# Attention and feed-forward layer on eight cores: first loads in halves on two queues, the 16-bit p made by GpSimd

## The chip, the cores and the metric

One Trainium2 chip; the same program runs on all 8 of its cores, each with one batch entry. The metric is device time in microseconds (us) of the slowest core. A core has TensorE (PE), VectorE (DVE), ScalarE (ACT), GpSimd (POOL) and SyncE (SP); "SPq" and "POOLq" in the rows are the instruction queues of SP and POOL when they issue transfers.

## What is computed

```python
xn = _layernorm(x, axis=-1)
# attention
logp = jax.nn.log_softmax(xn, axis=-1)
p = jnp.exp(logp)
neg_ent = jnp.sum(p * logp, axis=-1)
cross = jnp.einsum('bid,bjd->bij', p, logp)
kl = neg_ent[:, :, None] - cross
attn = jax.nn.softmax(-kl, axis=-1)
out = jnp.einsum('bij,bjd->bid', attn, xn)
# feed-forward, weights scaled by 1/127
h = jax.nn.silu(gate) * up
x = x + out + jnp.einsum('bsh,dh->bsd', h, wd)
```

x is 2048 x 1024 in fp32 per core, the hidden size 3072. Terms that are constant over j drop out of the softmax, so the scores are p times xn transposed, less the log-sum-exp of row j.

## The kernel before

**Tiles.** The 2048 tokens are 16 tiles of 128 rows (`NT`). Four phases follow one another on TensorE: scores for all tiles, attention output (L349 to L353), then six blocks of gate/up (L376, L390) and down projection (L426). The change is in the first, the *front*, and in the last stores.

**The front, tile by tile.** For tile t, VectorE's `stats(t)` takes mean and variance of x(t) in two halves and aggregates them (L532, L536, L539); ScalarE makes the reciprocal standard deviation (L463, L466); VectorE's `neg_mean_rstd(t)` multiplies it with the mean (L544). Then two things start from x(t): ScalarE's `exp_tile(t)` writes exp(xn) in fp32 with its sum (L474, the sum read out by a second instruction), and GpSimd writes xn in bf16 to `xntok` (L278). VectorE's `p_tok(t)` takes the reciprocal of the sum (L551) and writes p = exp(xn)/sum in bf16 to `ptile`, which has two slots (L558).

**Transposing.** Scores need p and xn with the features on partitions. p(0) to p(7) are transposed by TensorE in eight 128x128 pieces (L311) and evacuated by VectorE's `evac_pT(t)` (L565); p(8) to p(15) by a transposing DMA of SP (L253). xn is transposed by SP's DMA for all tiles (L259). TensorE's score units (L326) take a tile j of xnT and two or four tiles t of pT; `score_units` says which unit runs in which stage k, at most ten quarters of a unit in a stage; ScalarE evacuates each with exp (L492).

**What sets the order.** Nothing is scheduled at run time: each engine runs the list that its block writes, in order, and waits on semaphores. One stage k on VectorE is `p_tok(k-1)`, `neg_mean_rstd(k)`, `stats(k+1)`, `evac_pT(k-1)`. On ScalarE it is `rstd(k)`, half of the score evacuations, `exp_tile(k)`, `neg_lse(k-1)`, the other half. On TensorE, half of the score units, `transp_p(k-1)`, the other half. On SP, the transposing DMA of p(k-1) (for k over 8), that of xn(k), and `load_x(k+4)`. GpSimd has xn(0) to xn(15), after a load of the 128x128 identity that TensorE's transposes read.

**Loads and stores.** SP loads x(0) in two halves (L238), then x(1), x(2) once x(0) is in, x(3) once x(1) is in (L246), and further tiles one per stage. At the end SP stores each finished tile (L266); the last tile is finished in three column chunks of 512, 256 and 256 (`LAST`), stored one after the other (L269).

Of the kernel before, what the change touches and what calls it, by code (L numbers as in the profile page):

```python
# [12 lines left out]
ALU = mybir.AluOpType  # L13

T = 2048
D = 1024
H = 3072
NT = T // 128
NDC = D // 128
HBLK = 4  # L20
NBLK = H // 128 // HBLK
# [9 lines left out]
LAST = [(0, 512, 6), (512, 256, 7), (768, 256, 0)]  # L31

EARLY = 8
# [53 lines left out]
def build_nc():  # L87
# [9 lines left out]
    id_hbm = nc.dram_tensor("ident", [128, 128], BF16, kind="ExternalInput").ap()  # L97
# [5 lines left out]
    with contextlib.ExitStack() as ctx:  # L103
# [3 lines left out]
        def sem(name):  # L107
            return ctx.enter_context(nc.semaphore(name))
# [25 lines left out]

        s_id = sem("ident_in")
        s_x0 = [sem("x_in0_half%d" % h) for h in range(2)]
        s_x = [sem("x_in%d" % t) for t in range(NT)]
        s_xnTd = [sem("xnT_in%d" % t) for t in range(NT)]
        s_pTd = [sem("pT_in%d" % t) for t in range(NT)]  # L140
# [6 lines left out]
        s_mv = sem("meanvar")  # L147
        s_nmr = sem("neg_mean_rstd")
        s_rs = sem("recip_sum")
        s_pc = sem("p_tok")  # L150
        s_pTe = sem("pT_ev")
        s_rec = sem("att_rec")
        s_ate = sem("att_ev")
# [1 line left out]
        s_acc = sem("out_acc")  # L155

        s_xnc = sem("xn_tok")

        s_lnv = sem("lnvar")
        s_rstd = sem("rstd")  # L160
# [13 lines left out]
        def xs(t):  # L174
            return x_sb[:, t * D:(t + 1) * D]
# [29 lines left out]
        def e32_sl(t):  # L205
            return scr[:, (t % 2) * D:(t % 2 + 1) * D]

        def p_sl(t, c0, n):
            o = (t % 2) * D + c0
            return ptile[:, o:o + n]  # L210
# [22 lines left out]

        @block.sync
        def _(sy):
            for h in range(2):
                c = slice(h * 512, h * 512 + 512)
                sy.dma_start(out=xs(0)[:, c],  # L238
                             in_=x_r[:, 0, c]).then_inc(s_x0[h], 16)
            def load_x(t):  # L240

                if t == 2:
                    sy.wait_ge(s_x0[1], 16)
                elif t > 2:
                    sy.wait_ge(s_x[t - 2], 16)
                sy.dma_start(out=xs(t), in_=x_r[:, t, :]).then_inc(s_x[t], 16)  # L246

            for t in range(1, 4):
                load_x(t)
            for k in range(NT + 1):  # L250
                if k > EARLY:
                    sy.wait_ge(s_pc, k)
                    sy.dma_start(  # L253
                        out=dc_view(pT_gu[:, :], k - 1),
                        in_=p_sl(k - 1, 0, D),
                        transpose=True).then_inc(s_pTd[k - 1], 16)
                if k < NT:
                    sy.wait_ge(s_xnc, k + 1)
                    sy.dma_start(  # L259
                        out=dc_view(xnT[:, :], k), in_=xtok_sl(k, 0, D),  # L260
                        transpose=True).then_inc(s_xnTd[k], 16)
                if k + 4 < NT:
                    load_x(k + 4)
            for tt in range(NT - 1):
                sy.wait_ge(s_acc, (NBLK - 1) * NT + tt + 1)
                sy.dma_start(out=o_r[:, tt, :], in_=xs(tt)).then_inc(s_out, 16)  # L266
            for i, (c0, n, _bk) in enumerate(LAST):
                sy.wait_ge(s_acc, NBLK * NT + i)
                sy.dma_start(out=o_r[:, NT - 1, c0:c0 + n],  # L269
                             in_=xs(NT - 1)[:, c0:c0 + n]).then_inc(s_out, 16)  # L270
            sy.wait_ge(s_out, (NT - 1 + len(LAST)) * 16)

        @block.gpsimd
        def _(g):
            g.dma_start(out=sb_id[:, :], in_=id_hbm[:, :]).then_inc(s_id, 16)
            for t in range(NT):
                g.wait_ge(s_nmr, t + 1)
                g.tensor_scalar(  # L278
                    out=xtok_sl(t, 0, D), in0=xs(t),
                    scalar1=st_rstd[:, t:t + 1], scalar2=st_nmr[:, t:t + 1],  # L280
                    op0=ALU.mult, op1=ALU.add).then_inc(s_xnc, 1)
            for b in range(NBLK):
                o = (b % 2) * 8192
                rows = slice(b * 128, (b + 1) * 128)
                if b < 2:

                    g.wait_ge(s_m1, len(UNITS))
                else:
                    g.wait_ge(s_m3, (b - 1) * NPASS)
                g.dma_start(out=pT_gu[:, o:o + 4096],  # L290
                            in_=wg_hbm[rows, :]).then_inc(s_gu[b % 2], 16)
                g.dma_start(out=pT_gu[:, o + 4096:o + 8192],
                            in_=wu_hbm[rows, :]).then_inc(s_gu[b % 2], 16)
                if b < 2:

                    g.wait_ge(s_att, NT)
                else:
                    g.wait_ge(s_m5, (b - 1) * NT)
                o = HBLK * T + (b % 2) * HBLK * D
                g.dma_start(out=ex_hd[:, o:o + HBLK * D],  # L300
                            in_=wd_hbm[rows, :]).then_inc(s_wd[b % 2], 16)
# [158 lines left out]
        def _(a):  # L460
# [23 lines left out]
            def evac_score(n):  # L484
# [4 lines left out]
                if sg >= 2 and j == 0:  # L489
# [3 lines left out]
                             bank(SCORE_BANK[n], nt * 128), AF.Exp,  # L493
                             bias=st_nls[:, j:j + 1]).then_inc(s_m1e, 1)

            a.wait_ge(s_const, 1)

            a.activation(st_warm[:, :], st_eps[:, :], AF.Ln,
# [19 lines left out]
            for idx in range(NBLK * NPASS):  # L518
                a.wait_ge(s_m3, idx + 1)
                if idx >= 2:  # L520
                    a.wait_ge(s_hact, idx - 1)
                a.activation(e32_sl(idx), unit2((2 * idx) % 4),  # L522
                             AF.Silu, scale=S127).then_inc(s_silu, 1)

        @block.vector
        def _(v):
            def stats(t):
                qb = (t % 2) * 12
                v.wait_ge(s_x[t] if t else s_x0[0], 16)
                if t >= 2:  # L530
                    v.wait_ge(s_mv, t - 1)
                v.bn_stats(st_bn[:, qb:qb + 6],  # L532
                           xs(t)[:, 0:512]).then_inc(s_bn, 1)
                if t == 0:
                    v.wait_ge(s_x0[1], 16)
                v.bn_stats(st_bn[:, qb + 6:qb + 12],  # L536
                           xs(t)[:, 512:1024]).then_inc(s_bn, 1)
                v.wait_ge(s_bn, 2 * t + 2)
                v.bn_aggr(st_mv[:, 2 * t: 2 * t + 2],  # L539
                          st_bn[:, qb:qb + 12]).then_inc(s_mv, 1)  # L540
# [5 lines left out]
                    scalar=-1.0, in1=st_rstd[:, t:t + 1],  # L546
                    op0=ALU.mult, op1=ALU.mult).then_inc(s_nmr, 1)

            def p_tok(t):
                v.wait_ge(s_exp, t + 1)  # L550
                v.reciprocal(st_rs[:, t:t + 1],  # L551
                             st_s[:, t:t + 1]).then_inc(s_rs, 1)
                v.wait_ge(s_rs, t + 1)
                if 2 <= t < EARLY + 2:
                    v.wait_ge(s_pTr, t - 1)
                elif t >= EARLY + 2:
                    v.wait_ge(s_pTd[t - 2], 16)
                v.tensor_scalar(  # L558
                    out=p_sl(t, 0, D), in0=e32_sl(t),
                    scalar1=st_rs[:, t:t + 1], scalar2=None,  # L560
                    op0=ALU.mult).then_inc(s_pc, 1)

            def evac_pT(t):
                v.wait_ge(s_pTr, t + 1)
# [27 lines left out]
            stats(0)  # L592
            for k in range(NT + 1):
                if k >= 1:
                    p_tok(k - 1)
                if k < NT:
                    neg_mean_rstd(k)
                if k + 1 < NT:
                    stats(k + 1)
                if 1 <= k <= EARLY:  # L600
                    evac_pT(k - 1)
# [59 lines left out]
```

## Time and profile before

| what | us |
|---|---|
| median of 3 runs | 751.5 (750.95 to 751.76) |
| the profiled execution's own time | 751.83 |
| its span, slowest core (core 7) | 750.3 |
| spans of the other cores | 748.4 to 750.0 |
| TensorE busy | 728.5 (97%) |
| VectorE busy | 243.6 (32%) |
| ScalarE busy | 124.5 (17%) |
| GpSimd busy | 29.6 (4%) |

The busy times are those of one core, the slowest. The matmuls are pipelined and their ends are modelled, so a busy TensorE isn't one at its peak; the chain of waits says which instruction held up which. The granted TensorE clock is 0.998 to 1.000 on all cores. p(t), xn(t), transposes(t) and so on name tile t's instructions in the text.

### The profile page before, as it was taken

The page shows a single profiled execution, that of the slowest core. Times are in us where ns is not written, and L with a number is a line of the kernel's source. Part 1 is how long each engine was busy: PE and PEld are TensorE (multiplying, and loading weights), DVE is VectorE, ACT ScalarE, POOL GpSimd, SP SyncE. Part 2 cuts the span into 40 slices and gives each one's busy share as a digit, 9 for nine tenths or more (in the row PEclk, how much of TensorE's full clock was granted, in tenths as well). Part 3 has the DMA queues.
Part 4 walks back from the last instruction along what each step waited for, and adds up shares of the span by engine and source line. Part 5 has one row for each costly group of instructions (what it writes and reads, how often), then busy time and mean ns, then how long its engine had stood idle before and what let it go on. Part 6 is the DMA issues. An engine that isn't in the chain of part 4 may idle for free.

```text
span 750.3 us, 9241 instructions; the slowest of 8 cores (748.4 to 750.3 us)
## 1 busy us (share of the span) xinstructions
PE 728.5 (97%) x3716; PEld 362.5 (48%) x3716; DVE 243.6 (32%) x300; ACT 124.5 (17%) x203; POOL 29.6 (4%) x39
## 2 busy tenths in 40 slices
PE   1999999999999999999999999999999999999997
PEld 1664664664666444444444444444444444444443
DVE  5853020020122111551137211741146112731155
ACT  4776104104100111001110111001110111001100
POOL 2321000000000100000000000000000000000000
PEclk9999999999999999999999999999999999999999
DMA  8998000000700670720034300730052300000047
GB/s 205 226 203 155 1 1 0 2 0 1 105 9 2 100 124 1 110 42 17 1 50 62 57 0 1 112 58 0 1 76 40 54 1 0 1 1 1 0 167 281
DMA packets 33049, 42.56 MB, mean 57 GB/s; under 512 B 26208, under 2 KB 26464, under 8 KB 30704
## 3 DMA queue, kind: packets, MB, share of 16 engines
q0 software_dynamic: 2624, 18.91, 16.8%
q1 hardware_dynamic: 30384, 23.07, 13.0%
q8 instruction: 30, 0.49, 0.3%
q14 instruction: 11, 0.09, 0.1%
HBM read 46.17 MB, written 8.39 MB: 73 GB/s over the span
## 4 chain that ended last, share of the span: by engine, by line
PE 96%; DVE 1%; DMA 1%; issue 1%; SPq 0%; DVEq 0%
PE ps L376 22%; PE ps L390 22%; PE ps L426 22%; PE ps L326 15%; PE ps L353 5%; PE ps L349 5%; PE ps L351 5%; DMA x_sb<-x 1%; PE ps L311 0%; DVE st_bn L532 0%; DVE st_bn L536 0%; PE ps L416 0%; DVE ptile L558 0%; SPq L238 0%; DVE st_rs L551 0%
## 5 line engine op out<-in xcount | busy, mean ns | idle before, releaser
L376 PE MATMUL ps<-xnT,pT_gu 128*128 128x512 bf16 x768 | 173.6, 379 | 0.0
L390 PE MATMUL ps<-xnT,pT_gu 128*128 128x512 bf16 x768 | 173.6, 379 | 0.0
L426 PE MATMUL ps<-ex_hd 128*128 128x512 bf16 x760 | 165.0, 379 | 0.0
L614 DVE TENSOR_TENSOR ex_hd<-scr,ps 128x1024 bf16<-128x1024 f32 x48 | 58.6, 1221 | 279.9 <-ACT scr L522 279.9
L620 DVE SCALAR_TENSOR_TENSOR x_sb<-ps,x_sb 128x1024 f32<-128x1024 f32 x95 | 115.7, 1223 | 41.4 <-PE ps L426 41.4
L390 PEld LDWEIGHTS ps<-xnT,pT_gu 128*128 128x128 bf16 x768 | 75.2, 98 | 90.6
L376 PEld LDWEIGHTS ps<-xnT,pT_gu 128*128 128x128 bf16 x768 | 75.1, 98 | 90.5
L522 ACT ACTIVATE scr<-ps 128x1024 f32<-128x1024 f32 x48 | 49.2, 1024 | 413.4 <-PE ps L390 413.4
L426 PEld LDWEIGHTS ps<-ex_hd 128*128 128x128 bf16 x760 | 74.4, 98 | 89.7
L326 PE MATMUL ps<-pT_gu,xnT 128*128 128x512 bf16 (+1 forms) x576 | 114.0, 360 | 0.1
L326 PEld LDWEIGHTS ps<-pT_gu,xnT 128*128 128x128 bf16 x576 | 56.9, 99 | 54.7 <-issue 0.6
L353 PE MATMUL ps<-xntok,ex_hd 128*128 128x341 bf16 x256 | 78.9, 308 | 0.0
L349 PE MATMUL ps<-xntok,ex_hd 128*128 128x342 bf16 x256 | 78.9, 308 | 0.0
L351 PE MATMUL ps<-xntok,ex_hd 128*128 128x342 bf16 x256 | 78.9, 308 | 0.0
L492 ACT ACTIVATE ex_hd<-ps,st_nls 128x512 bf16<-128x512 f32 (+1 forms) x72 | 45.0, 638 | 100.6 <-PE ps L326 100.5
L572 DVE RECIPROCAL recd<-ps 128x1 f32<-128x1 f32 x16 | 2.7, 168 | 156.4 <-PE ps L353 156.4
L351 PEld LDWEIGHTS ps<-xntok,ex_hd 128*128 128x128 bf16 x256 | 24.9, 97 | 12.9
L349 PEld LDWEIGHTS ps<-xntok,ex_hd 128*128 128x128 bf16 x256 | 24.9, 97 | 12.9
L353 PEld LDWEIGHTS ps<-xntok,ex_hd 128*128 128x128 bf16 x256 | 24.9, 97 | 12.7
L311 PE MATMUL ps<-sb_id,ptile 128*128 128x128 bf16 x64 | 6.5, 262 | 16.5 <-DVE ptile L558 16.5
L474 ACT ACTIVATE scr<-x_sb,st_nmr,st_rstd 128x1024 f32<-128x1024 f32 x16 | 19.8, 1238 | 9.2 <-DVE st_nmr L544 9.2
L278 POOL TENSOR_SCALAR xntok<-x_sb,st_rstd,st_nmr 128x1024 bf16<-128x1024 f32 x16 | 19.1, 1194 | 43.6 <-DVE st_nmr L544 43.6
(30 smaller groups left out, 108.9 us busy)
## 6 DMA issues: line engine op xcount, KB each, us to landing
x_sb<-x SPq DMA_DIRECT2D x15, 512.0 KB, 5.3
o<-x_sb SPq DMA_DIRECT2D x15, 512.0 KB, 2.9
pT_gu<-wg POOLq DMA_DIRECT2D x6, 1024.0 KB, 10.7
pT_gu<-wu POOLq DMA_DIRECT2D x6, 1024.0 KB, 16.3
ex_hd<-wd POOLq DMA_DIRECT2D x6, 1024.0 KB, 10.0
x_sb<-x SPq DMA_DIRECT2D x2, 256.0 KB, 2.8
xnT<-xntok SPq DMA_TRANSPOSE x16, 4.4
o<-x_sb SPq DMA_DIRECT2D x1, 256.0 KB, 3.6
```

Source lines behind the costliest of these rows:

```text
L326: ins = te.matmul(bank(SCORE_BANK[n], nt * 128), xnT_sl(dc, j * 128, 128), pT_sl(dc, t0 * 128, nt * 128), start=(dc == 0), stop=(dc == NDC ...
L349: te.matmul(bank(bk, C3), lhsT, xtok_sl(j, 0, C3), start=st_, stop=sp_)
L351: te.matmul(bank(bk + 1, C3), lhsT, xtok_sl(j, C3, C3), start=st_, stop=sp_)
L353: ins = te.matmul(bank(bk + 2, C3 - 1), lhsT, xtok_sl(j, 2 * C3, C3 - 1), start=st_, stop=sp_)
L376: te.matmul(gate[:, q * 512:(q + 1) * 512], wg_sl(b, dc, hcb), xnT_sl(dc, th * 1024 + q * 512, 512), start=(dc == 0), stop=(dc == NDC - 1))
L390: ins = te.matmul(up[:, q * 512:(q + 1) * 512], wu_sl(b, dc, hcb), xnT_sl(dc, th * 1024 + q * 512, 512), start=(dc == 0), stop=(dc == NDC ...
L426: ins = te.matmul(out[:, q * 512:(q + 1) * 512], hact_sl(hcb, tt * 128, 128), wd_sl(b, hcb, q * 512, 512), start=(hcb == 0), stop=(hcb == ...
L474: a.activation(e32_sl(t), xs(t), AF.Exp, bias=st_nmr[:, t:t + 1], scale=st_rstd[:, t:t + 1], accum_out=st_s[:, t:t + 1]).then_inc(s_exp, 1)
L492: a.activation(ex_sl(sg, j, t0 % 4 * 128, nt * 128), bank(SCORE_BANK[n], nt * 128), AF.Exp, bias=st_nls[:, j:j + 1]).then_inc(s_m1e, 1)
L522: a.activation(e32_sl(idx), unit2((2 * idx) % 4), AF.Silu, scale=S127).then_inc(s_silu, 1)
L614: v.tensor_tensor(out=hact_sl(hcb, th * 1024, 1024), in0=e32_sl(idx), in1=unit2((2 * idx + 1) % 4), op=ALU.mult).then_inc(s_hact, 1)
L620: v.scalar_tensor_tensor(out=xs(tt), in0=unit2(tt % 4), scalar=S127SQ, in1=xs(tt), op0=ALU.mult, op1=ALU.add).then_inc(s_acc, 1)
```

## The change

The first four half loads, x(0) and x(1) by columns 0 to 511 and 512 to 1023, are issued by SP (first halves) and ScalarE (second halves); x(2) follows on SP without a wait, then the identity, which GpSimd loaded before; x(3) and x(4) wait for x(0) and x(1), and later tiles are loaded one stage earlier. `p_tok` is split: VectorE keeps the reciprocal (`recip_sum`), GpSimd multiplies, with a second operation that adds 0.0, ahead of its xn of the next tile. The middle chunk of the last tile's output is stored by ScalarE's queue.

```diff
@@ sync
-            for h in range(2):
-                c = slice(h * 512, h * 512 + 512)
-                sy.dma_start(out=xs(0)[:, c],
-                             in_=x_r[:, 0, c]).then_inc(s_x0[h], 16)
+            for t in range(2):
+                sy.dma_start(out=xs(t)[:, 0:512],
+                             in_=x_r[:, t, 0:512]).then_inc(s_xh[t][0], 16)
...
-                if t == 2:
-                    sy.wait_ge(s_x0[1], 16)
-                elif t > 2:
-                    sy.wait_ge(s_x[t - 2], 16)
+                if t == 3 or t == 4:
+                    sy.wait_ge(s_xh[t - 3][0], 16)
+                    sy.wait_ge(s_xh[t - 3][1], 16)
+                elif t > 4:
+                    sy.wait_ge(s_x[t - 3], 16)
...
-            for t in range(1, 4):
+            load_x(2)
+            sy.dma_start(out=sb_id[:, :], in_=id_hbm[:, :]).then_inc(s_id, 16)
+            for t in range(3, 5):
                 load_x(t)
...
-                if k + 4 < NT:
-                    load_x(k + 4)
+                if k + 5 < NT:
+                    load_x(k + 5)
...
-            for i, (c0, n, _bk) in enumerate(LAST):
+            for i in (0, 2):
+                c0, n, _bk = LAST[i]
@@ gpsimd
-            g.dma_start(out=sb_id[:, :], in_=id_hbm[:, :]).then_inc(s_id, 16)
-            for t in range(NT):
+            def xn_tok(t):
                 g.wait_ge(s_nmr, t + 1)
...
+            def p_tok(t):
+                g.wait_ge(s_rs, t + 1)
+                if 2 <= t < EARLY + 2:
+                    g.wait_ge(s_pTr, t - 1)
+                elif t >= EARLY + 2:
+                    g.wait_ge(s_pTd[t - 2], 16)
+                g.tensor_scalar(
+                    out=p_sl(t, 0, D), in0=e32_sl(t),
+                    scalar1=st_rs[:, t:t + 1], scalar2=0.0,
+                    op0=ALU.mult, op1=ALU.add).then_inc(s_pc, 1)
+
+            for k in range(NT + 1):
+                if k >= 1:
+                    p_tok(k - 1)
+                if k < NT:
+                    xn_tok(k)
@@ scalar, ahead of everything, and at the end
+            for t in range(2):
+                a.dma_start(out=xs(t)[:, 512:1024],
+                            in_=x_r[:, t, 512:1024]).then_inc(s_xh[t][1], 16)
...
+            c0, n, _bk = LAST[1]
+            a.wait_ge(s_acc, NBLK * NT + 1)
+            a.dma_start(out=o_r[:, NT - 1, c0:c0 + n],
+                        in_=xs(NT - 1)[:, c0:c0 + n]).then_inc(s_out, 16)
@@ vector
-            def p_tok(t):
+            def recip_sum(t):
                 v.wait_ge(s_exp, t + 1)
                 v.reciprocal(st_rs[:, t:t + 1],
                              st_s[:, t:t + 1]).then_inc(s_rs, 1)
-                v.wait_ge(s_rs, t + 1)
-                if 2 <= t < EARLY + 2:
-                    v.wait_ge(s_pTr, t - 1)
-                elif t >= EARLY + 2:
-                    v.wait_ge(s_pTd[t - 2], 16)
-                v.tensor_scalar(
-                    out=p_sl(t, 0, D), in0=e32_sl(t),
-                    scalar1=st_rs[:, t:t + 1], scalar2=None,
-                    op0=ALU.mult).then_inc(s_pc, 1)
...
                 if k >= 1:
-                    p_tok(k - 1)
+                    recip_sum(k - 1)
```

VectorE, one stage of the front before (k = 1; the numbers at the left count its instructions):

```order
10 L551 RECIPROCAL st_rs<-st_s 128x1
11 L558 TENSOR_SCALAR ptile<-scr,st_rs 128x1024
12 L544 SCALAR_TENSOR_TENSOR st_nmr<-st_mv,st_rstd 128x1
13 L532 BN_STATS st_bn<-x_sb 128x6
14 L536 BN_STATS st_bn<-x_sb 128x6
15 L539 BN_AGGR st_mv<-st_bn 128x2
16 L565 COPY pT_gu<-ps 128x8x128
17 L551 RECIPROCAL st_rs<-st_s 128x1
```

And the same stage in the change:

```order
10 L580 RECIPROCAL st_rs<-st_s 128x1
11 L573 SCALAR_TENSOR_TENSOR st_nmr<-st_mv,st_rstd 128x1
12 L561 BN_STATS st_bn<-x_sb 128x6
13 L565 BN_STATS st_bn<-x_sb 128x6
14 L568 BN_AGGR st_mv<-st_bn 128x2
15 L585 COPY pT_gu<-ps 128x8x128
16 L580 RECIPROCAL st_rs<-st_s 128x1
```

The making of p is gone from between the reciprocal and neg_mean_rstd; the evacuation still stands ahead of the next reciprocal.

GpSimd in the front now, in place of the identity's load and sixteen xn in a row, with the semaphores that each instruction waits for:

```order
5 L282 TENSOR_SCALAR xntok<-x_sb,st_rstd,st_nmr 128x1024 [waits neg_mean_rstd]
6 L293 TENSOR_SCALAR ptile<-scr,st_rs 128x1024 [waits recip_sum]
7 L282 TENSOR_SCALAR xntok<-x_sb,st_rstd,st_nmr 128x1024 [waits neg_mean_rstd]
8 L293 TENSOR_SCALAR ptile<-scr,st_rs 128x1024 [waits recip_sum]
9 L282 TENSOR_SCALAR xntok<-x_sb,st_rstd,st_nmr 128x1024 [waits neg_mean_rstd]
10 L293 TENSOR_SCALAR ptile<-scr,st_rs 128x1024 [waits recip_sum,p_tr]
```

p(k-1) stands ahead of xn(k), and from tile 2 on it waits for the transposes of the tile two before, whose slot of `ptile` it takes.

## Rows read from the trace of the kernel before

**Rows 1.** Page of the slowest core: head, and engines in the chain that ended last.
```profile
span 750.3 us, 9241 instructions; the slowest of 8 cores (748.4 to 750.3 us)
...
PE 96%; DVE 1%; DMA 1%; issue 1%; SPq 0%; DVEq 0%
```

**Rows 2.** Waits of the first 30 us: who waited for whom, us, times, longest.
```profile
PE ps L311 <- DVE ptile L558: 16.5, 4, 11.7
```

**Rows 3.** Timeline, first tile: start us, us, engine, line, operation [idle before <- releaser].
```profile
7.69 0.19 ACT L474 ACTIVATION_READ_ACCUMULATOR scr<-x_sb,st_nmr,st_rstd 128x1 f32 x1
...
9.04 0.69 DVE L532 BATCH_NORM_STATS2 st_bn<-x_sb 128x6 f32<-128x512 f32 x1 [2.59 <-DMA x_sb<-x]
...
10.55 0.14 DVE L551 RECIPROCAL st_rs<-st_s 128x1 f32<-128x1 f32 x1
...
11.48 0.15 DVE L544 SCALAR_TENSOR_TENSOR st_nmr<-st_mv,st_rstd 128x1 f32<-128x1 f32 x1
...
11.71 1.01 PE L311 MATMUL ps<-sb_id,ptile 128*128 128x128 bf16 x8 [11.71 <-DVE ptile L558]
...
11.80 1.20 POOL L278 TENSOR_SCALAR xntok<-x_sb,st_rstd,st_nmr 128x1024 bf16<-128x1024 f32 x1 [3.97 <-DVE st_nmr L544]
```

**Rows 4.** Timeline, stage of tile 3, from one reciprocal to the next.
```profile
16.78 0.15 DVE L551 RECIPROCAL st_rs<-st_s 128x1 f32<-128x1 f32 x1
...
18.11 1.19 POOL L278 TENSOR_SCALAR xntok<-x_sb,st_rstd,st_nmr 128x1024 bf16<-128x1024 f32 x1 [1.96 <-DVE st_nmr L544]
...
18.12 1.01 PE L311 MATMUL ps<-sb_id,ptile 128*128 128x128 bf16 x8 [2.25 <-DVE ptile L558]
...
19.36 0.67 DVE L565 COPY pT_gu<-ps 128x1024 bf16<-128x1024 bf16 x1
...
19.94 0.15 DVE L551 RECIPROCAL st_rs<-st_s 128x1 f32<-128x1 f32 x1
```

**Rows 5.** Timeline, TensorE's transposes of p(3), p(4), p(5), p(6), and an evacuation.
```profile
21.27 1.01 PE L311 MATMUL ps<-sb_id,ptile 128*128 128x128 bf16 x8 [0.44 <-DVE ptile L558]
...
24.81 0.61 PE L311 MATMUL ps<-sb_id,ptile 128*128 128x128 bf16 x8
...
27.85 0.61 PE L311 MATMUL ps<-sb_id,ptile 128*128 128x128 bf16 x8
...
32.63 0.61 PE L311 MATMUL ps<-sb_id,ptile 128*128 128x128 bf16 x8
...
33.34 0.69 DVE L565 COPY pT_gu<-ps 128x1024 bf16<-128x1024 bf16 x1 [1.27 <-PE ps L311]
```

**Rows 6.** Timeline, 50 to 71 us: SyncE's transposing DMAs, GpSimd's xn, VectorE's p, TensorE's gap.
```profile
50.69 1.19 POOL L278 TENSOR_SCALAR xntok<-x_sb,st_rstd,st_nmr 128x1024 bf16<-128x1024 f32 x1 [2.87 <-DVE st_nmr L544]
...
56.12 2.52 SPq L259 DMA_TRANSPOSE xnT<-xntok  x1
...
56.19 0.75 DVE L558 TENSOR_SCALAR ptile<-scr,st_rs 128x1024 bf16<-128x1024 f32 x1 [3.67 <-DMA pT_gu<-ptile]
...
67.47 1.30 SPq L259 DMA_TRANSPOSE xnT<-xntok  x1
...
70.99 0.99 PEld L326 LDWEIGHTS ps<-pT_gu,xnT 128*128 128x128 bf16 x6 [0.57 <-issue]
```

**Rows 7.** Windows: stretch, its us, busy us per engine, PEclk, DMA share, GB/s.
```profile
0.00:4.00 4.00, 0.00 (x0) 0.00 (x0) 0.31 (x3) 1.58 (x2) 0.88 (x5) 1.00 0.42 138
4.00:6.50 2.50, 0.00 (x0) 0.00 (x0) 1.54 (x4) 0.50 (x2) 0.00 (x0) 1.00 0.90 134
6.50:9.50 3.00, 0.00 (x0) 0.00 (x0) 0.46 (x1) 1.33 (x2) 1.18 (x1) 1.00 0.72 231
```

**Rows 8.** Timeline, the end: VectorE's last three results, SyncE's last two stores.
```profile
744.67 1.34 DVE L626 SCALAR_TENSOR_TENSOR x_sb<-ps,x_sb 128x512 f32<-128x512 f32 x3
...
745.85 1.30 SPq L269 DMA_DIRECT2D o<-x_sb  x2
```

**Rows 9.** Timeline of core 2: statistics of the second half of x(0).
```profile
6.30 0.69 DVE L536 BATCH_NORM_STATS2 st_bn<-x_sb 128x6 f32<-128x512 f32 x1 [1.26 <-DMA x_sb<-x]
```

More of the change, by code:

```diff
@@ L136, in build_nc @@
         s_id = sem("ident_in")
-        s_x0 = [sem("x_in0_half%d" % h) for h in range(2)]
+        s_xh = [[sem("x_in%d_half%d" % (t, h)) for h in range(2)]
+                for t in range(2)]
         s_x = [sem("x_in%d" % t) for t in range(NT)]
@@ L149, in build_nc @@
         s_rs = sem("recip_sum")
-        s_pc = sem("p_tok")
         s_pTe = sem("pT_ev")
@@ L157, in build_nc @@
         s_xnc = sem("xn_tok")
+        s_pc = sem("p_tok")
         s_lnv = sem("lnvar")
@@ L528, in stats @@
                 qb = (t % 2) * 12
-                v.wait_ge(s_x[t] if t else s_x0[0], 16)
+                v.wait_ge(s_xh[t][0] if t < 2 else s_x[t], 16)
                 if t >= 2:
@@ L533, in stats @@
                            xs(t)[:, 0:512]).then_inc(s_bn, 1)
-                if t == 0:
-                    v.wait_ge(s_x0[1], 16)
+                if t < 2:
+                    v.wait_ge(s_xh[t][1], 16)
                 v.bn_stats(st_bn[:, qb + 6:qb + 12],
```

## The prediction

> **What bounds the kernel now.** I read the chain that ended last first: it is 96% TensorE, nearly all matmuls that stand back to back [rows 1]. So only what lies before the unbroken stream, after it, or in a gap of it can be gained or lost. The waits of the first 30 us say where that is: 16.5 us of TensorE idling for p, in four waits, the first of 11.7 us [rows 2]. The rows of the first tile show why p(0) is late: exp(0) is complete at 7.88 (7.69 + 0.19), yet its reciprocal runs at 10.55, because VectorE's queue first holds the statistics of x(1), which wait for their load until 9.04 (2.59 us idle) [rows 3]. Next come the stages of one tile each. VectorE is never idle there for long: reciprocal at 16.78, p, statistics, evacuation of the transposes, next reciprocal at 19.94, a period of 3.16 us [rows 4]. TensorE catches up at the transposes of p(3), at 21.27; from then on it stands still only once, for 0.57 us [rows 5, 6]. **What I have to find is therefore when transposes(3) start, and whether a new gap opens later.**
>
> **Part 1, the loads.** Both halves of x(0) now leave together, on two queues, and those of x(1) right behind; before, x(1) was the third issue of one queue. 138 GB/s over 4.0 us are 0.552 MB, so when x(0) (0.524 MB) is in, 0.028 MB of x(1) are too. The remaining 0.496 MB come at what the same stretch moved before: 134 GB/s to 6.5 (0.335 MB), then 231 GB/s, 0.161/0.231 = 0.7 us, thus at 7.2 [rows 7]. Upper end: no gain, just under 9.04. Lower end: whenever it lands before 6.4, what decides is exp(0), which lets the reciprocal run at 8.0 and no sooner. I take 7.2, as the rates of just these microseconds are the nearest row. The statistics start at 7.3, with 0.1 allowed for the semaphore; reciprocal(0) follows after 1.51 (9.04 to 10.55), so at 8.8, 1.75 earlier. x(2) no longer waits for x(0); 1.58 MB had been moved by 9.5, and three tiles are 1.57, so it is there when needed at 9.8. The identity goes from GpSimd's queue to SP's behind x(2): it should land by 9.6, before transposes(0) at 10.5, and costs nothing; if it is a microsecond late, so is everything. ScalarE's two load issues (an SP issue of a load holds its queue about half a microsecond) put off its table load by one, and its first work comes only after the statistics of x(0): nothing.
>
> **Part 2, p on GpSimd.** On VectorE p took 0.75 us and went from the reciprocal's start to TensorE in 1.16 us (10.55 to 11.71); from tile 2 on, where one more semaphore is waited for on each side, in 1.34 (16.78 to 18.12). GpSimd's p isn't in the trace. Its nearest row is GpSimd's own xn: same input and output types, same 128x1024, 1.20 and 1.19 us [rows 3, 4]. As bounds I take 1.1 (the second operation is a constant) and 1.5. GpSimd starts 0.32 after VectorE's releasing instruction starts (11.48 to 11.80) [rows 3]. So reciprocal to TensorE becomes 0.32 + 1.19 + 0.15 = 1.66, and 1.83 from tile 2 on. VectorE gets 0.75 us per tile free, but its queue keeps the evacuation ahead of the next reciprocal, so a ring replaces its busy time: reciprocal, p on GpSimd, eight transposes (1.01 us and 0.10 to the evacuation, 0.71 together once they take 0.61) [rows 5], evacuation, and 0.58 after its start the next reciprocal (19.36 to 19.94). That is 1.66 + 1.11 + 0.58 = 3.35 for tile 1, and 3.52 after it, against 3.16. **VectorE's relief is not a gain: the next thing late is the evacuation.**
> From reciprocal(0) at 8.8: transposes(0) at 10.46 (before 11.71), reciprocal(1) 12.15 (13.70; its other road, statistics of x(2) from 9.8, ends at 11.4), (2) 15.50 (16.78), (3) 19.02 (19.94), transposes(3) 20.85 (21.27). The 1.75 has shrunk to 0.42. Then TensorE has 3.54 us of work to transposes(4) (21.27 to 24.81): free at 24.39, p(4) ready at 20.85 + 1.69 + 1.83 = 24.37. One stage on, the ring needs 0.71 + 0.58 + 1.83 = 3.12 against 3.04 of work: 0.08 lost. After that TensorE has 4.8 us per stage. **Left: 0.34 us.**
> xn(k) now stands behind p(k-1) on GpSimd and starts 0.32 + 1.19 and a few hundredths after the reciprocal, some 1.55, in place of 1.33 (16.78 to 18.11); SP's transposing DMAs and load_x queue behind both. exp(k) and the statistics wait for neither. In the stages before 38 us nobody waits for xnT. Later SP's queue is itself the slow part: it issues xnT(12) at 56.12, 4.2 us after GpSimd ended it (50.69 + 1.19), and that one DMA holds it for 2.52 [rows 6]. There the later p is covered, and one x load (about 0.6 us of SP, 0.5 MB) has moved out of this stretch to the left. Cost: nothing; without that cover, see the last rival.
>
> A rule of the Trainium skill speaks against the change. On VectorE neg_mean_rstd(1) reads two operands in SBUF, and it follows the first statistics of x(1) by 2.44 (9.04 to 11.48), thus at 9.74, while GpSimd would be in p(0) until 10.31; no row of before has the two together. (The Trainium skill, SBUF — State Buffer, Who interferes with whom: a VectorE instruction with two SBUF inputs and a GpSimd one that reads SBUF exclude each other for the whole instruction. By it the sum ends as the third rival below.) In later stages neg_mean_rstd(k) is next behind the reciprocal in VectorE's queue, 0.15 us long, before GpSimd has begun.
>
> **Part 3, the end.** VectorE's last result is there at 746.01 (744.67 + 1.34), but SP, whose last two issues fill 745.85 to 747.15, starts its store only half-way, at 746.5 [rows 8]. The chunk before moves to ScalarE, idle by then. With 0.15 from result to issue it is 746.16 in place of 746.5: 0.35 us, if it lands as long after as now. Bounds: 0 (stores limited by bandwidth) and 0.4.
>
> **The sum.** The profiled execution took 751.83 (span 750.29); less 0.34, less 0.35: 751.14. It stands 0.33 above the median of the runs, 751.5, so I forecast a median of **750.8**. With p at 1.5 us on GpSimd four more 0.3 are lost (752.0); with x(1) at its early end 0.8 more are won (750.0). Differences under 0.2%, 1.5 us, are about what a measurement of this kernel can't tell from none.
>
> **Rivals.**
> *The loads pay more* (0.25). x(1) is in by 6.4, so reciprocal(0) runs at 8.0 and transposes(3) at 20.05; and the stores, three issues spread over two queues, land nearer to the quicker cores, whose spans are up to 1.9 us shorter (748.4 against 750.3) with the same stream [rows 1]. 1.22 - 0.08 + 0.35 + 0.5 = 2.0 us: median 749.5. For: two queues in place of one, and x(1) no longer behind an issue that waits its turn. Against: only 134 GB/s came from 4.0 to 6.5, with x(1) and then x(2) in flight.
> *The loads pay nothing, the longer road is paid in full* (0.12). x(1) is in at about 9 as before, or a half of x(0) is late on one core, as on core 2, where VectorE idled 1.26 us for it until 6.30 [rows 9]; the slowest core sets the time. From reciprocal(0) at 10.55: 13.90, 17.25, 20.77, transposes(3) 22.60, 1.33 later. +1.33 + 0.08 - 0.35: median 752.5.
> *The two engines exclude each other in stage 1* (0.05). neg_mean_rstd(1) goes from 9.74 to 10.31, the statistics of x(2) with it, evacuation(0) to 11.9 and reciprocal(1) to 12.48: 0.33 less, 751.1.
> *Slower: the late p reaches the end of the front* (0.08). From tile 8 on pT goes through SP, and p(t) waits until pT(t-2) has landed (3.67 us at p(12)) [rows 6]. Each p is complete 1.58 after its reciprocal's start, before 1.08. If each of the seven tiles from 9 hands its 0.5 to the next, less 0.6 for the load that left, xnT(15) lands 2.9 later; on core 7 TensorE has no slack there, as its 0.57 gap falls 3.5 after SP's issue of xnT(15) at 67.47. Less 0.35: a median of 754.0. It decides once the front slips by over 0.4 us in this stretch. Against: SP is already the later one.
>
> **How the numbers follow.** Forecast 0.50; the rivals 0.25, 0.12, 0.05, 0.08. Faster by over 0.2% (under 750.0) holds the first rival and a little of the forecast, 0.27; slower (over 753.0) the last and a little of the second, 0.09; within, 0.64. The range 749.3 to 752.6 leaves out the last rival and the tail of the first.
>
> **What would show it.** Right: statistics(1) at about 7.3; GpSimd's p at 1.19 us; periods of reciprocals near 3.4 in place of 3.16; transposes(0) over a microsecond earlier, transposes(3) by less than half of that; the last store issued some 0.35 sooner after the last result. Wrong: periods under 3.2; a TensorE gap over 0.5 near 70 us; a p of another length; x(1) past 8.5.

## The result, and the profile after

**Slower: a median of 753.55 us (8 runs, 752.86 to 753.94) against 751.52 for the kernel before on the same chip; the ratio is 1.003 (95% interval 1.0022 to 1.0039).** The prediction said 750.8 with a range of 749.3 to 752.6. The ratios, here and below, leave out executions in the slow state, in which the cores of one die or both run at a lower clock (one here, of 787.76 us); the medians count every execution.

The page of the slowest core, core 5: its head, the engines of the chain that ended last, and the row of the transposes of p (busy us, mean ns, then idle time before them):

```profile
span 752.4 us, 9244 instructions; the slowest of 8 cores (748.9 to 752.4 us)
...
PE 97%; DMA 1%; DVE 1%; issue 1%; POOL 0%; ACT 0%; DVEq 0%; POOLq 0%; ACTq 0%
...
L332 PE MATMUL ps<-sb_id,ptile 128*128 128x128 bf16 x64 | 6.9, 274 | 18.2 <-POOL ptile L293 18.2
```

TensorE still bounds the kernel, and its idle time for p has grown from 16.5 us [rows 2] to 18.2, now put down to GpSimd. The timeline of that core, first tile (start, duration, idle time before):

```profile
6.91 0.69 DVE L561 BATCH_NORM_STATS2 st_bn<-x_sb 128x6 f32<-128x512 f32 x1 [5.65 <-DMA x_sb<-x]
...
9.41 0.69 DVE L561 BATCH_NORM_STATS2 st_bn<-x_sb 128x6 f32<-128x512 f32 x1
...
10.99 0.16 DVE L580 RECIPROCAL st_rs<-st_s 128x1 f32<-128x1 f32 x1
...
11.33 1.11 POOL L293 TENSOR_SCALAR ptile<-scr,st_rs 128x1024 bf16<-128x1024 f32 x1 [0.48 <-DVE st_rs L580]
...
11.79 0.65 DVE L573 SCALAR_TENSOR_TENSOR st_nmr<-st_mv,st_rstd 128x1 f32<-128x1 f32 x1 [0.64 <-ACT st_rstd L487]
...
12.59 1.01 PE L332 MATMUL ps<-sb_id,ptile 128*128 128x128 bf16 x8 [12.59 <-POOL ptile L293]
...
17.76 0.15 DVE L580 RECIPROCAL st_rs<-st_s 128x1 f32<-128x1 f32 x1
...
18.15 1.11 POOL L293 TENSOR_SCALAR ptile<-scr,st_rs 128x1024 bf16<-128x1024 f32 x1 [1.08 <-DVE st_nmr L573]
...
19.51 1.01 PE L332 MATMUL ps<-sb_id,ptile 128*128 128x128 bf16 x8 [2.46 <-POOL ptile L293]
...
20.63 0.69 DVE L585 COPY pT_gu<-ps 128x1024 bf16<-128x1024 bf16 x1 [1.15 <-PE ps L332]
...
21.23 0.15 DVE L580 RECIPROCAL st_rs<-st_s 128x1 f32<-128x1 f32 x1
```

x(1) no longer keeps VectorE waiting (no idle time before 9.41), but x(0) does, until 6.91, and reciprocal(0) runs at 10.99, later than the 10.55 of [rows 3]. From 17.76 on the ring can be read off: reciprocal, p on GpSimd, transposes, an evacuation for which VectorE has stood idle 1.15 us, reciprocal again at 21.23. That is a period of 3.47 against the 3.16 of [rows 4].

TensorE on the same core, from the transposes of p(3) on:

```profile
22.98 1.01 PE L332 MATMUL ps<-sb_id,ptile 128*128 128x128 bf16 x8 [0.76 <-POOL ptile L293]
23.79 3.62 PE L347 MATMUL ps<-pT_gu,xnT 128*128 128x256 bf16 x16
27.20 1.06 PE L332 MATMUL ps<-sb_id,ptile 128*128 128x128 bf16 x8
28.06 3.19 PE L347 MATMUL ps<-pT_gu,xnT 128*128 128x256 bf16 x16
31.09 0.61 PE L332 MATMUL ps<-sb_id,ptile 128*128 128x128 bf16 x8
...
40.65 0.61 PE L332 MATMUL ps<-sb_id,ptile 128*128 128x128 bf16 x8
```

From 22.98 on nothing waits here, yet transposes(3) to (4) take 4.22 us and (4) to (5) 3.89, where they took 3.54 and 3.04 before [rows 5]. The score matmuls of the same two stages on core 7 of the kernel before:

```profile
22.08 2.89 PE L326 MATMUL ps<-pT_gu,xnT 128*128 128x256 bf16 x16
...
25.25 2.76 PE L326 MATMUL ps<-pT_gu,xnT 128*128 128x256 bf16 x16
```

So sixteen score matmuls took 3.62 and 3.19 us in place of 2.89 and 2.76, and transposes(4) 1.06 in place of 0.61: TensorE ran at a slow pace for longer.
**Where the 2.1 us of the span are**, slowest core against slowest core (before core 7, after core 5):

| stretch | before | after | change |
|---|---|---|---|
| to reciprocal(0) | 10.55 | 10.99 | +0.44 |
| reciprocal(0) to transposes(3) | 10.72 | 11.99 | +1.27 |
| transposes(3) to transposes(7) | 16.15 | 17.67 | +1.52 |
| transposes(7) to TensorE's end | 707.74 | 707.47 | -0.27 |
| TensorE's end to the last landing | 5.13 | 4.27 | -0.86 |

The end on core 5, VectorE's last results and SyncE's last two stores:

```profile
748.39 1.03 SPq L274 DMA_DIRECT2D o<-x_sb  x2
...
747.63 1.34 DVE L646 SCALAR_TENSOR_TENSOR x_sb<-ps,x_sb 128x512 f32<-128x512 f32 x3
```

The issues end at 749.42, 0.45 behind the last result (748.97); before it was 1.14 [rows 8]. The fourth line of the table is the gap of [rows 6], which the change no longer has: shown as 0.57 us, it made the way from transposes(7) to the attention output only 0.26 longer (42.23 on core 7 before, 41.97 on all cores after). As medians over the eight cores, transposes(3) went from 20.78 to 22.03 and transposes(7) from 36.95 to 38.64, and the first entry of the clock's record from 23.1 (20.56 to 25.53) to 26.1 (20.19 to 28.92).

### The profile page after: what moved, and what is told of

Its sections match the earlier page's. It is cut to its first block, busy times and chain, and to the rows that moved or that the text cites. A ratio compares the mean times of both kernels' runs of the same rounds, so it can differ in the third digit from the quotient of the medians.

```text
span 752.4 us, 9244 instructions; the slowest of 8 cores (748.9 to 752.4 us)
## 1 busy us (share of the span) xinstructions
PE 729.9 (97%) x3716; PEld 363.6 (48%) x3716; DVE 235.1 (31%) x284; ACT 124.7 (17%) x203; POOL 46.6 (6%) x54
## 4 chain that ended last, share of the span: by engine, by line
PE 97%; DMA 1%; DVE 1%; issue 1%; POOL 0%; ACT 0%; DVEq 0%; POOLq 0%; ACTq 0%
PE ps L411 22%; PE ps L397 22%; PE ps L447 22%; PE ps L347 15%; PE ps L374 5%; PE ps L372 5%; PE ps L370 5%; DMA x_sb<-x 1%; PE ps L332 1%; POOL ptile L293 0%; DVE st_bn L565 0%; PE ps L437 0%; DVE st_bn L561 0%; ACT st_lnv L484 0%; DVE pT_gu L585 0%
## 5 line engine op out<-in xcount | busy, mean ns | idle before, releaser
L311 POOL DMA_DIRECT2D pT_gu<-wg x6 | 3.3, 557 | 344.9 <-PE ps L411 217.3
L332 PE MATMUL ps<-sb_id,ptile 128*128 128x128 bf16 x64 | 6.9, 274 | 18.2 <-POOL ptile L293 18.2
```

## Experiments: which part costs

**E1: p back on VectorE, loads and store as in the change.**

```diff
@@ gpsimd
-                if k >= 1:
-                    p_tok(k - 1)
@@ vector, behind the reciprocal, with the waits of the kernel before
+                v.tensor_scalar(
+                    out=p_sl(t, 0, D), in0=e32_sl(t),
+                    scalar1=st_rs[:, t:t + 1], scalar2=None,
+                    op0=ALU.mult).then_inc(s_pc, 1)
```

> The change with p made by VectorE again; the loads, the identity's place and the last stores stay as changed. Theory A (the ring through GpSimd costs 1.3 us up to transposes(3): 12.05 us from reciprocal(0) to transposes(3) against 10.7 before, and the loads gain nothing for the slowest core): reciprocal(0) at 8.9 to 11.0 depending on the core as with the change, reciprocal(0) to transposes(3) back at 10.7, periods 3.16, the median near 752.0, about 1.5 below the change and within 0.1% of before. Rival B (the loads are the whole loss): the time stays at 753.5.

751.18, ratio to before 0.9999 (0.9991 to 1.0008), 0.8 under the expectation. The whole loss is gone, so it is the price of p on GpSimd; and the loads and the store together bring nothing that can be measured. Transposes(3) start at 20.87 as a median of the cores (before 20.78), transposes(3) to (7) take 15.9 on every core: the clock is quick in time, too.

**E2: the loads of before, the rest of the change kept.** The edit also gives the identity back to GpSimd's queue and loads later tiles four stages ahead, as before; that part isn't printed.

```diff
-            for t in range(2):
-                sy.dma_start(out=xs(t)[:, 0:512],
-                             in_=x_r[:, t, 0:512]).then_inc(s_xh[t][0], 16)
+            for h in range(2):
+                c = slice(h * 512, h * 512 + 512)
+                sy.dma_start(out=xs(0)[:, c],
+                             in_=x_r[:, 0, c]).then_inc(s_xh[0][h], 16)
...
-            load_x(2)
-            sy.dma_start(out=sb_id[:, :], in_=id_hbm[:, :]).then_inc(s_id, 16)
-            for t in range(3, 5):
+            for t in range(1, 4):
                 load_x(t)
...
```

> The change with the loads of before (x(0) in halves on one queue, x(1) third, x(2) after x(0), the identity on GpSimd, four tiles ahead); p stays on GpSimd, the middle store on ScalarE. Theory A: reciprocal(0) at 9.5 to 10.8 as before, then 12.05 to transposes(3), so the slowest core's are 1.3 later than before, less 0.35 to 0.8 for the stores: 752.2 to 752.8. Rival B (the loads are the whole loss): 751.

753.62, ratio 1.0032 (1.002 to 1.0045): as slow as the change. Transposes(3) at 21.83 (median) and 22.22 (slowest) against 22.03 and 22.98. The new loads neither cause the loss nor soften it.

**E3: the kernel before with nothing but the middle chunk's store on ScalarE.**

```diff
-            for i, (c0, n, _bk) in enumerate(LAST):
+            for i in (0, 2):
+                c0, n, _bk = LAST[i]
...
+            c0, n, _bk = LAST[1]
+            a.wait_ge(s_acc, NBLK * NT + 1)
+            a.dma_start(out=o_r[:, NT - 1, c0:c0 + n],
+                        in_=xs(NT - 1)[:, c0:c0 + n]).then_inc(s_out, 16)
```

> The kernel before with nothing changed but the middle store of the last tile, which ScalarE issues. Both theories: the last store is issued 0.35 sooner after the last result; if stores land as long after their issue as before, 751.15; if bandwidth limits them, 751.5; if two queues also land sooner, 750.7.

751.14, ratio 1.0001 (0.9992 to 1.001). If the store gives anything it is under 0.6 us. The slowest cores' last stretch of 5.13 against 4.27, in the table above, needn't be its doing: in the kernel before itself four cores took 5.12 to 5.14 for it and the other four 4.25 to 4.41, with the same stores.

## Experiments: why the loads give nothing

In the change the first statistics start at 6.28 to 6.91 on cores 0, 2, 5 and 7, and at 4.33 to 4.56 on 1, 3, 4 and 6: one late core in each of the pairs (0,1), (2,3), (4,5), (6,7). The windows of cores 4 and 5 of the change, whose last two columns are the DMA engines' busy share and GB/s:

```profile
core 4: us, PE busy (x) PEld busy (x) DVE busy (x) ACT busy (x) POOL busy (x), PEclk, DMA share, GB/s
0.00:4.00 4.00, 0.00 (x0) 0.00 (x0) 0.13 (x2) 1.58 (x2) 0.20 (x4) 1.00 0.47 145
...
core 5: us, PE busy (x) PEld busy (x) DVE busy (x) ACT busy (x) POOL busy (x), PEclk, DMA share, GB/s
0.00:4.00 4.00, 0.00 (x0) 0.00 (x0) 0.13 (x2) 1.58 (x2) 0.20 (x4) 1.00 0.38 82
```

Over the four pairs these first 4 us read 98 and 155, 90 and 146, 145 and 82, 159 and 98 GB/s; before, 140 and 116, 122 and 138, 137 and 112, 110 and 138. The sum of a pair has not grown (227 to 257 after, 248 to 260 before), only its division has changed: what one core gains the other loses. (The Trainium skill, HBM Reference, Specifications (TRN2): the two cores of a domain share its bandwidth. The sums of the first 4 us agree with it, but they don't show that this bandwidth is the limit: from 10 to 20 us the same pairs moved 494 to 547 GB/s.)

**E4: the change, with the halves of x(1) held back until both halves of x(0) have landed.**

```diff
@@ sync, and the same on ScalarE's queue
             for t in range(2):
+                if t == 1:
+                    sy.wait_ge(s_xh[0][0], 16)
+                    sy.wait_ge(s_xh[0][1], 16)
```

> The change, but both queues hold back x(1) until x(0) has landed. Theory C (x(0) is late, up to 6.9 on the slowest core, because x(1), x(2) and the identity are in flight beside it): first statistics at 3.8 to 4.6 on most cores, second half no later than 4.7; x(1) lands some 4.5 after its issue at 4.5, reciprocal(0) at about 10.3 with little spread over the cores, and the slowest core gains 0.5: 753.0. Rival D (x(0) is late because of traffic of the other cores, whatever this core has in flight): first statistics still at 6 to 7 on about half of the cores, x(1) then later than with the change, 754 to 755.

755.04, ratio 1.0052 (1.0039 to 1.0065). First and second tile on core 4 of E4, the slower core of its pair:

```profile
5.23 0.69 DVE L567 BATCH_NORM_STATS2 st_bn<-x_sb 128x6 f32<-128x512 f32 x1 [3.96 <-DMA x_sb<-x]
...
10.53 0.69 DVE L567 BATCH_NORM_STATS2 st_bn<-x_sb 128x6 f32<-128x512 f32 x1 [2.38 <-DMA x_sb<-x]
```

x(0) is now early on all eight cores (4.25 to 5.24), so what made it late was what is in flight behind it, on the core itself or its partner: x(1), and with it x(2) and the identity, which follow in the same queue and which E4 holds back too. But the loss has moved to x(1): on one core of each pair its statistics start at 9.62 to 10.53, on the other at 7.72 to 7.98. Holding back costs more than it gives. Why it is always one core of a pair, and which, no run here settles.

## Experiments: the ring, and the two engines

**E5: VectorE takes each reciprocal ahead of the evacuation.** The order on VectorE is the only edit.

```diff
             for k in range(NT + 1):
-                if k >= 1:
-                    recip_sum(k - 1)
                 if k < NT:
                     neg_mean_rstd(k)
                 if k + 1 < NT:
                     stats(k + 1)
+                if k < NT:
+                    recip_sum(k)
                 if 1 <= k <= EARLY:
```

> The change with one thing moved on VectorE: reciprocal(k) stands ahead of evacuation(k-1), so p on GpSimd no longer waits for the evacuation. Theory A (the ring reciprocal, p on GpSimd, transposes, evacuation, reciprocal sets the period of 3.3 to 3.5): the period falls to what the single engines need, 2.5 to 2.8; reciprocal(3) comes some 2 us sooner than with the change, transposes(3) on the slowest core at 20.7 or less, and the time is 751.0 or under. Rival B (GpSimd's p is slow for another reason, its own queue or the lock between the engines): the period stays at 3.3 or more and the time at 753.5.

751.27, ratio 1.0001 (0.9992 to 1.001): the loss of the change is gone, with p still on GpSimd and the loads as late as ever. So the loss came from the evacuation that stood in the queue ahead of the next reciprocal. From reciprocal(0) to transposes(3) it is 10.9 (before 10.7, change 12.0); the latest transposes(3) are at 22.04 in place of 22.98, the latest transposes(7) at 38.16 in place of 40.65, so over half of what is won by then lies behind transposes(3), where the clock's level decides. The timeline of its slowest core:

```profile
17.18 0.16 DVE L580 RECIPROCAL st_rs<-st_s 128x1 f32<-128x1 f32 x1
...
17.28 0.69 DVE L585 COPY pT_gu<-ps 128x1024 bf16<-128x1024 bf16 x1
17.58 1.11 POOL L293 TENSOR_SCALAR ptile<-scr,st_rs 128x1024 bf16<-128x1024 f32 x1 [0.61 <-DVE st_rs L580]
...
17.89 0.81 DVE L573 SCALAR_TENSOR_TENSOR st_nmr<-st_mv,st_rstd 128x1 f32<-128x1 f32 x1
...
20.28 0.16 DVE L580 RECIPROCAL st_rs<-st_s 128x1 f32<-128x1 f32 x1
```

The period is 3.10, not the 2.5 to 2.8 that I expected, and not far below before's 3.16, though VectorE has 0.75 us less to do. neg_mean_rstd takes 0.81 us for 128x1 values, where it took 0.15 [rows 3]: it starts at 17.89 and ends at 18.70, and GpSimd's p ends at 18.69 (17.58 + 1.11). ScalarE's exp and GpSimd's xn wait for it. The change shows the same in stage 1 on all cores: 11.79 + 0.65 and 11.33 + 1.11 are both 12.44 (and again in stage 10, 0.68 to 0.70 us).

**E8: the change, with neg_mean_rstd written with one tensor and one scalar operand per row.** The product is the same.

```diff
-                v.scalar_tensor_tensor(
+                v.tensor_scalar(
                     out=st_nmr[:, t:t + 1], in0=st_mv[:, 2 * t:2 * t + 1],
-                    scalar=-1.0, in1=st_rstd[:, t:t + 1],
+                    scalar1=st_rstd[:, t:t + 1], scalar2=-1.0,
```

> The change with neg_mean_rstd as a tensor_scalar: one tensor input and the reciprocal standard deviation as the per-row scalar, in place of two tensor inputs. Theory L (two SBUF inputs exclude GpSimd's p): neg_mean_rstd(1), 0.65 us long in the change where the others take 0.15, is back at 0.15 and ends before p(0) does; reciprocal(1) comes 0.1 to 0.35 sooner, and the time is 753.3. Rival M (any VectorE instruction with these operands is held up): still 0.65, 753.5.

Core 4, the stage in which both overlap:

```profile
10.90 1.11 POOL L293 TENSOR_SCALAR ptile<-scr,st_rs 128x1024 bf16<-128x1024 f32 x1 [0.48 <-DVE st_rs L580]
...
11.33 0.21 DVE L573 TENSOR_SCALAR st_nmr<-st_mv,st_rstd 128x1 f32<-128x1 f32 x1 [0.60 <-ACT st_rstd L487]
```

The block is gone: 0.21 us in the midst of p. (The Trainium skill, SBUF — State Buffer, Who interferes with whom: a VectorE instruction with two SBUF inputs contends with a GpSimd one that reads SBUF, and the two exclude each other. E5 and E8 agree with it, for a second input of one column; E8 changes the kind of instruction along with the number of inputs, and no run separates the two.) Reciprocal(0) to (1) falls from 3.45 to 3.30 and no more, and the time stays: 753.56, ratio 1.0027 (1.0017 to 1.0037). The block exists and isn't what made the change slow.

**E9: the edits of E5 and E8 together.**

> The change with both: reciprocal(k) ahead of evacuation(k-1), and neg_mean_rstd as a tensor_scalar with one tensor input. With the reciprocal moved alone, neg_mean_rstd took 0.56 to 0.81 us in each stage, ending when GpSimd's p ended, and the period was 3.0 to 3.1. Theory A+L (ring and exclusion are two separate costs, and the second took the place of the first): the period falls to 2.5 to 2.6, what GpSimd needs for p and xn; reciprocal(3) 1.0 to 1.5 sooner than with the reciprocal moved alone; 750.3. Rival (something else sets the 3.0): period unchanged, 751.2.

Its slowest core:

```profile
16.27 0.16 DVE L580 RECIPROCAL st_rs<-st_s 128x1 f32<-128x1 f32 x1
...
16.67 1.11 POOL L293 TENSOR_SCALAR ptile<-scr,st_rs 128x1024 bf16<-128x1024 f32 x1 [0.39 <-DVE st_rs L580]
...
17.03 0.21 DVE L573 TENSOR_SCALAR st_nmr<-st_mv,st_rstd 128x1 f32<-128x1 f32 x1
...
18.83 0.16 DVE L580 RECIPROCAL st_rs<-st_s 128x1 f32<-128x1 f32 x1
```

The period is 2.56 against before's 3.16. **750.32, ratio 0.9986 (0.9976 to 0.9995): quicker than the kernel before, and some 3 us quicker than the change** (by the two ratios, as the chips differ). Transposes(3) start 1.37 earlier than before as a median of the cores (19.41), yet the time falls by 0.95 only. The slowest core sets it, and there they start at 20.59 (before, at the latest, 21.53). And a new wait follows on all cores, here on that one:

```profile
22.70 0.16 DVE L580 RECIPROCAL st_rs<-st_s 128x1 f32<-128x1 f32 x1 [1.03 <-ACT scr L495]
22.80 0.69 DVE L585 COPY pT_gu<-ps 128x1024 bf16<-128x1024 bf16 x1
...
23.63 1.03 PE L347 MATMUL ps<-pT_gu,xnT 128*128 128x256 bf16 x8 [1.46 <-DVE pT_gu L585]
```

Now the evacuation stands behind a reciprocal that waits for exp(4), and exp(4) itself stands on ScalarE behind a score evacuation that waited 1.42 us for TensorE. Transposes(3) to (4) take 3.91 for it (before 3.16 to 4.22).

**E10: E9 with the loads of before.**

> The same, with the loads of before. Theory A+L, and the loads being even: period 2.5 to 2.6 as well, reciprocal(0) at 9.5 to 10.8, the time within 0.5 of the previous one, about 750.3. If the new loads do help once the period is short, this one is slower by 0.5 or more.

750.45, ratio 0.9994 (0.9985 to 1.0003). Transposes(3) at 19.69. Between the two load schemes no difference shows here either; whether this version is quicker than before stays open.

## Experiments: TensorE's slow pace

The first groups of transposes, between idle times of some 2 us, take 0.70 us from the start of the first piece to that of the last, later ones 0.39. The quicker pace came, before, at transposes(3) on two cores, (4) on five and (5) on one; after the change at (3) on two, (4) on three and (5) on three, among them the slowest. Three kernels put filler matmuls of a zeroed tile into an unused bank to keep TensorE busy; they add this work and leave nothing out.

**E6: the change with 24 fillers ahead of transposes(0) and four in each of three stages. E7: the same in the kernel before.**

```diff
+            te.wait_ge(s_fill, 1)
+            filler(24)
             te.wait_ge(s_id, 16)
...
                     transp_p(k - 1)
+                if 1 <= k <= 3:
+                    filler(4)
```

> The change with matmuls on a zeroed tile added on TensorE in its idle time, into a PSUM bank that nothing uses yet: 24 of 512 columns before the first transposes, 4 after each of the first three groups. Theory C (of the 2.1 us some 0.8 are TensorE's slower pace, kept one or two groups longer since it idles more between the groups): the eight transposes take 0.61 from the first or second group on, transposes(3) to transposes(7) take 15.8 us on all cores in place of 15.7 to 17.7, the time falls by 1 to 1.5, to 752.3. Rival D (the pace doesn't matter, since p is waited for): transposes(3) to (7) unchanged in sum, 753.5.

> The kernel before with the same added matmuls. Theory C: transposes(3) to (7), 15.9 to 17.3 there, become 15.7; a gain of 0.3 to 0.8, 750.8. Rival D: 751.4. If the added work delays a group of transposes: up to 752.

E6: 753.87, ratio 1.0032 (1.002 to 1.0044). The windows of its cores 2 and 0 (the column behind the busy times is the granted clock):

```profile
core 2: us, PE busy (x) PEld busy (x) DVE busy (x) ACT busy (x) POOL busy (x), PEclk, DMA share, GB/s
...
10.00:20.00 10.00, 5.15 (x33) 2.95 (x34) 7.25 (x19) 6.76 (x19) 7.30 (x7) 0.67 1.11 235
20.00:30.00 10.00, 8.77 (x61) 5.65 (x59) 6.76 (x16) 5.31 (x15) 5.24 (x6) 0.82 0.97 234
...
core 0: us, PE busy (x) PEld busy (x) DVE busy (x) ACT busy (x) POOL busy (x), PEclk, DMA share, GB/s
...
10.00:20.00 10.00, 5.23 (x43) 3.09 (x44) 8.15 (x21) 6.32 (x17) 6.99 (x7) 1.00 1.08 294
```

Core 6 of E6, its windows and its transposes(1) and (5):

```profile
core 6: us, PE busy (x) PEld busy (x) DVE busy (x) ACT busy (x) POOL busy (x), PEclk, DMA share, GB/s
...
12.00:25.00 13.00, 10.87 (x54) 6.48 (x56) 8.70 (x23) 6.85 (x17) 8.32 (x8) 0.50 1.05 257
26.00:31.00 5.00, 3.88 (x31) 2.38 (x30) 4.45 (x9) 4.10 (x10) 3.69 (x4) 1.00 0.81 182
...
15.86 1.01 PE L334 MATMUL ps<-sb_id,ptile 128*128 128x128 bf16 x8 [0.73 <-POOL ptile L295]
...
27.47 0.61 PE L334 MATMUL ps<-sb_id,ptile 128*128 128x128 bf16 x8 [0.76 <-POOL ptile L295]
```

Here the record of the clock begins before the transposes, and the two go together: at 0.50 a group takes 1.01, at 1.00 it takes 0.61, with the same idle time ahead of it. So the slow pace is the clock's lower level. On cores 0, 3, 4, 5 and 7 the quicker pace is there from the first transposes or from transposes(2) at the latest: transposes(3) to (7) take 15.7 in place of up to 17.7, and they end at 748.0 to 749.8. On core 2, and likewise 1 and 6, the clock was up while the fillers ran, fell at 11.6 to 13.4 us, after TensorE had stood idle behind them for 2.65 to 3.80 us, waiting for p(0) or the identity, and rose again at 23.4 to 25.2; they end at 752.3 to 752.9. Fillers ahead thus buy the upper level on some cores and not on those whose p(0) is late, and the slowest core sets the time. E7: 751.34, ratio 0.9999 (0.9989 to 1.0009): transposes(3) to (7) take 15.9 to 16.0 on all cores (before 15.9 to 17.3), but there wasn't much to win in the kernel before, and cores 2 and 3 have a new gap before the attention output (transposes(7) to it 42.7 and 43.8 in place of 41.97).

**E11: E9 with three fillers in each of two stages, and none ahead.**

```diff
                     transp_p(k - 1)
+                if 2 <= k <= 3:
+                    filler(3)
```

> The first of these three with three matmuls of 512 columns on a zeroed tile after transposes(1) and after transposes(2), none before the first group. Theory C (the slower pace costs, and the 24 added matmuls of the earlier run cost the granted clock of some cores, 0.67 to 0.82 there between 10 and 30 us): the granted clock stays at 1.00, transposes(3) already take 0.61, and 0.3 to 0.6 us are won: 749.9. Rival: no gain, or the granted clock falls again.

751.07, ratio 0.9997 (0.9988 to 1.0006): the 0.3 to 0.6 us expected weren't won. Transposes(3) take 0.61 on all cores, and no core falls back to the lower level. But they start at 20.31 as a median of the cores (E9 19.41), and (4) follow 3.92 later on five cores, as in E9 (3.91), and 3.29 to 3.42 later on three: the fillers put off the transposes by more than the pace returns.

## Why the prediction was wrong, step by step

**What bounds the kernel: right.** All that moved lies before the unbroken stream of TensorE; behind transposes(7) only the gap and the landing of the last store differ. Of the 2.8 us by which the forecast of the span was too low (0.69 less against 2.1 more), 2.2 are Part 1, 1.4 the step from transposes(3) on; the gap (0.3) and the end (0.5) count the other way.

**Part 1, the loads: this step failed.** It put x(1)'s statistics at 7.3 and reciprocal(0) at 8.8, 1.75 sooner. Measured: 8.50 and 10.05 as medians (before 8.55 and 10.07), and 9.41 and 10.99 on the slowest core. On cores 1, 3 and 6 it was right: 7.33 to 7.54, and 8.85 to 9.05. Their partners paid for it. The rates of [rows 7] were read on core 7 alone and carried to all cores as if each had its own; the windows ahead of E4 show how unevenly a pair's two cores share. The late half of core 2 [rows 9] was the sign, and stood only in a rival. E2, with the loads of before, takes as long as the change: the 1.75 us that were to pay for the longer ring never came on the core that counts. The identity, given no cost, was late on core 3, where transposes(0) wait for it until 11.30 (core 1, with the same reciprocal, 10.61); that core isn't the slowest.

**Part 2, the ring: right, in kind and size.** p on GpSimd takes 1.11 to 1.13 (forecast 1.19), the period is 3.31 to 3.48 (forecast 3.35 and 3.52; only the first on core 3, 4.08, is longer, for the identity), and from reciprocal(0) to transposes(3) it is 11.99 on the slowest core (forecast 20.85 - 8.80 = 12.05; before 10.72). E5 shows that the evacuation ahead of the reciprocal is what makes it.

**The step from transposes(3) on failed too: a term was missing.** "Then TensorE has 3.54 us of work to transposes(4)" took before's duration, in which part of the matmuls ran at the upper clock level (of the next stage's 3.04, all), and put the loss at 0.08. It was 4.22 and 3.89: +1.52 to transposes(7) on the slowest core. The medians of transposes(3) and (7) moved by 1.25 and 1.69, thus +0.44 in the middle. I had seen 1.01 turn into 0.61 in [rows 5], and treated it as belonging to the tile number. It belongs to the clock, which rose at 24.08 on the slowest core before and at 28.92 after. What that costs can be read inside the change, on its cores 0 and 7: reciprocal(0) at 10.55 and 10.75, transposes(3) at 22.56 and 22.75, but the clock up at 22.11 and 26.93, transposes(7) at 38.28 and 39.59, spans of 750.1 and 751.3 us. So some 1.1 us go to the clock's late rise there. Why it rose so much later on one of two cores with nearly the same work no run here settles; each kernel is traced in one execution, so how late the slowest core's rise falls may in part be chance.

**Part 3, the store: not shown.** The last issues end 0.45 us behind the last result, before 1.14, so the issue is sooner; 0.35 in the time lies within E3's interval, as does nothing.

**The rivals.** Nearest was "the loads pay nothing, the longer road is paid in full" at 752.5 and a chance of 0.12: +1.33 forecast for the start of transposes(3), +1.45 measured on the slowest cores (21.53 to 22.98, each the latest of its eight). What it lacked is the clock's late rise. "The loads pay more" fell with Part 1. The exclusion in stage 1 came about (0.56 to 0.66 in place of 0.15 us), but in the change it costs nothing that the time shows (E8). "The late p reaches the end of the front" didn't: no gap of TensorE near 70 us on any core.

## What to carry to other kernels

Before work is moved off an engine, follow the loop through its queue: VectorE got 0.75 us per tile free and lost 0.3 per tile, because an instruction that waits for the moved work stood ahead of the one that releases it; with the queue reordered and the blocked operand gone (E9), the same move pays.
